# The pass over node rows moved into the sort's blocks of a graph-transformer layer

### Which function is being tuned?

```python
xn = _layernorm(x, axis=-1)
x = x + _L0_gnn_ref(xn, edge_index, ...) + _L0_mix_ref(xn[None], ...)[0]
x = x + _L0_ffn_ref(_layernorm(x, axis=-1)[None], ...)[0]

# _L0_gnn_ref
h = features @ W_layer.T + b_layer
a1 = (h @ w_a1.T + b_a1)[:, 0]
a2 = (h @ w_a2.T + b_a2)[:, 0]
v = jax.nn.leaky_relu(a1[row] + a2[col], negative_slope=LEAKY_SLOPE)
# softmax of v over the edges of each row, then
out = jax.ops.segment_sum(att[:, None] * h[col], row, num_segments=n)

# _L0_mix_ref, with feature map elu + 1 on q and k
q = feature_map(x @ wq + bq); k = feature_map(x @ wk + bk); v = x @ wv + bv
kv = jnp.einsum('blhd,blhe->bhde', k, v); k_sum = jnp.sum(k, axis=1)
out = (q kv) / (q k_sum + 1e-06) @ wo + bo
```

### Which lines change?

The pass over the 50 node tiles no longer follows the sort: its tiles are "units" that sit in the sort's blocks 2 to 13, four or five to a block. On TensorE a unit follows ranks of the sort, and a block's second half is put in place behind the ranks of the next block's third group of the four. The statistics run on VectorE in blocks 0 and 1, where also the list of items is made (now with one matmul). In a unit ScalarE normalises, copies the turned rows, splits the keys and copies the table rows; GpSimd adds the two parts of the key features and sums them, between its scatters; the biases enter by a bf16 matmul of three rows. The queries are no longer made there. The turned rows are stored instead, and the loop over items loads them and makes the query features itself: per item four matmuls, two pairs of VectorE operations and one exponential. The output bias of the linear attention enters by a matmul in the loop and no longer by GpSimd.

```diff
...
-        q_store = nc.dram_tensor("query_features", [T, 128, DC * R], F32, kind="Internal").ap()
+        xn_store = nc.dram_tensor("normalised_turned", [T, 128, DC * R], F32, kind="Internal").ap()
...
+            FIRST = 2
+            STARTS_AT, ROW_STEPS = 256, 10
+            UNITS = [[] for _ in range(NB)]
+            for t in range(T):
+                UNITS[FIRST + min(t * (NB - FIRST) // T, NB - FIRST - 1)].append(t)
...
+                    for t in range(T):
+                        u = t % 2
+                        sp.wait_ge(xnT_done, t + 1)
+                        sp.dma_start(xn_store[t:t + 1].rearrange("c p f -> (c p) f"),
+                                     xnT[:, u].rearrange("p c r -> p (c r)")).then_inc(xnT_out[u], 16)
+                        sp.wait_ge(h_done, t + 1)
+                        sp.dma_start(table[t * R:(t + 1) * R, :], ht[:, u, 0:TW]).then_inc(table_out[u], 16)
...
+                    def scatter(n, c):
+
+                        if c == 0:
+                            pool.wait_ge(slots_ready, n + 1)
+                            pool.wait_ge(edges_ready, 2 * n + 2)
                         u = n % 2
-                        pool.wait_ge(slots_ready, n + 1)
-                        pool.wait_ge(edges_ready, 2 * n + 2)
-                        for c in range(GC):
-                            pool.indirect_dma_start(
-                                groups, bass.IndirectOffsetOnAxis(ap=slot_buf[:, u, c:c + 1], axis=0),
-                                edge_buf[:, u, c * GS:(c + 1) * GS, :].rearrange("p k w -> p (k w)"), None
-                            ).then_inc(scattered[u], 16)
+                        pool.indirect_dma_start(
+                            groups, bass.IndirectOffsetOnAxis(ap=slot_buf[:, u, c:c + 1], axis=0),
+                            edge_buf[:, u, c * GS:(c + 1) * GS, :].rearrange("p k w -> p (k w)"), None
+                        ).then_inc(scattered[u], 16)
+
+                    def k_features(t):
+
+                        u = t % 2
+                        pool.wait_ge(ke_done, t + 1)
+                        if t >= 2:
+                            pool.wait_ge(kx_psum, t - 1)
+                            pool.wait_ge(acc_done, t - 1)
+                        pool.tensor_tensor(ks[:, u, :], re[:, u, 0, :], re[:, u, 1, :], ALU.add).then_inc(ks_done, 1)
+                        pool.wait_ge(ks_done, t + 1)
+                        if t >= 1:
+                            pool.wait_ge(acc_done, t)
+                        pool.tensor_tensor(ks_sum, ks_sum, ks[:, u, :], ALU.add).then_inc(acc_done, 1)
+
+                    for m in range(1, NB + 1):
+                        units = UNITS[m] if m < NB else []
+                        c = 0
+                        for i, t in enumerate(units):
+                            k_features(t)
+                            for _ in range(2 if i < 3 else 0):
+                                scatter(m - 1, c)
+                                c += 1
+                        for c in range(c, GC):
+                            scatter(m - 1, c)
...
-                        pool.wait_ge(xn_done, t + 1)
-                        pool.tensor_tensor(X[:, t, :], X[:, t, :], bo, ALU.add).then_inc(bo_added, 1)
...
-                            pe.wait_ge(selected, g - 1)
+                            pe.wait_ge(chosen, g - 1)
...
-                    def put(n):
-
-                        if n >= 2:
-                            pe.wait_ge(edges_ready, 2 * n - 2)
-                        to = bank[6 + n % 2][:, 0:128]
-                        for h in range(2):
-                            pe.wait_ge(moved_made, 3 * (2 * n + h + 1))
-                            for j in range(HW):
-                                mm = pe.matmul(to, part_hot[:, h, j, :], moved[:, h, j, :], start=h == 0 and j == 0,
-                                               stop=h == 1 and j == HW - 1)
-                            mm.then_inc(placed_psum, 1)
+                    def put(n, h):
+
+                        pe.wait_ge(moved_made, 3 * (2 * n + h + 1))
+                        to = bank[1][:, 128 * (n % 2):128 * (n % 2 + 1)]
+                        for j in range(HW):
+                            mm = pe.matmul(to, part_hot[:, h, j, :], moved[:, h, j, :], start=h == 0 and j == 0,
+                                           stop=h == 1 and j == HW - 1)
+                        mm.then_inc(placed_psum, 1)
...
+                    def turn(t):
+
+                        pe.wait_ge(xn_done, t + 1)
+                        if t:
+                            pe.wait_ge(kr_done, 2 * t)
+                        for c in range(DC):
+                            mm = pe.transpose(bank[0][:, c * R:(c + 1) * R], xn[:, t % 4, c * 128:(c + 1) * 128],
+                                              ident[0:R, 0:R])
+                        mm.then_inc(xnT_psum, 1)
+
+                    def key_products(t):
+
+                        pe.wait_ge(ks_done, t + 1)
+                        for c in range(DC):
+                            mm = pe.matmul(bank[6][:, c * D:(c + 1) * D], ks[:, t % 2, c * 128:(c + 1) * 128], xn[:, t % 4, :],
+                                           start=t == 0 and c == 0, stop=t == T - 1, skip_group_check=True)
+                        mm.then_inc(kx_psum, 1)
+
+                    def unit(t):
+
+                        if t == 0:
+                            pe.wait_ge(WT_done, 1)
+                            pe.wait_ge(row_done, ROW_STEPS)
+                            pe.wait_ge(va_done, 3)
+                            turn(0)
+                        u = t % 2
+                        pe.wait_ge(xnT_done, t + 1)
+                        pe.matmul(bank[0][0:R, D:2 * D], ones3, row3[:, BK_AT:BK_AT + D], start=True, stop=False)
+                        for c in range(DC):
+                            mm = pe.matmul(bank[0][0:R, D:2 * D], xnT[:, u, c, :], wk[:, c, :], start=False, stop=c == DC - 1)
+                        mm.then_inc(k_psum, 1)
+                        if t:
+                            pe.wait_ge(a12_done, t)
+                        pe.matmul(bank[7][0:R, 0:D + 3], ones3, row3[:, 0:D + 3], start=True, stop=False)
+                        for c in range(DC):
+                            mm = pe.matmul(bank[7][0:R, 0:D + 3], xnT[:, u, c, :], WT[:, c, :], start=False, stop=c == DC - 1)
+                        mm.then_inc(h_psum, 1)
+                        if t >= 2:
+                            key_products(t - 2)
+                        if t < T - 1:
+                            turn(t + 1)
...
+                    block_starts(0)
                     for n in range(NB):
-                        block_starts(n)
-                        for g in range(GPB * n + 2, min(GPB * n + GPB + 2, NB * GPB)):
-                            ranks(g)
-                        put(n)
-                    pe.wait_ge(edges_ready, 2 * NB)
-                    pe.wait_ge(weights_in, 16 * 15)
-
+                        ranks(GPB * n + 2)
+                        if n:
+                            put(n - 1, 1)
+                        ranks(GPB * n + 3)
+                        for t in UNITS[n][0:1]:
+                            unit(t)
+                        if n + 1 < NB:
+                            ranks(GPB * n + 4)
+                            ranks(GPB * n + 5)
+                        if n == 0:
+                            items()
+                        if n == 1:
+                            table_weights()
+                        for t in UNITS[n][1:-1]:
+                            unit(t)
+                        if n + 1 < NB:
+                            pe.wait_ge(moved_made, 3 * (2 * n + 1))
+                            block_starts(n + 1)
+                        put(n, 0)
+                        for t in UNITS[n][-1:]:
+                            unit(t)
+                    put(NB - 1, 1)
+                    for t in range(T - 2, T):
+                        key_products(t)
...
+                    def normalise(t):
+
+                        if t >= 4:
+                            act.wait_ge(kx_psum, t - 3)
+                        act.activation(xn[:, t % 4, :], X[:, t, :], ACT.Identity, bias=shift[:, t:t + 1],
+                                       scale=rstd[:, t:t + 1]).then_inc(xn_done, 1)
+
+                    def turned(t):
+
                         act.wait_ge(xnT_psum, t + 1)
-                        act.copy(xnT[:, u].rearrange("p c r -> p (c r)"), bank[0][:, 0:DC * R]).then_inc(xnT_done, 1)
-
-                    def k_and_q(t, u, ahead):
-                        if ahead:
-                            act.wait_ge(q_psum, t)
-                            turned(t + 1, 1 - u)
-                        act.wait_ge(km_done, t + 1)
-                        act.activation(km, km, ACT.Exp).then_inc(ke_done, 1)
-                        act.wait_ge(q_done, t)
```

(132 more changed lines are left out.)

433 lines of the change are left out of this document (174 added, 259 removed).

### What does the profiler show before the change?

The page is one execution under the profiler, slowest core; times in us unless marked ns, Lnnn a source line. Parts: engine busy times, 40 slices in busy tenths (PEclk is TensorE's granted clock), DMA queues, the critical chain, the costliest instruction groups (busy, mean ns, idle before and its releaser), DMA issues. The chain is left out here.

```text
span 2031.4 us, 28833 instructions
## 1 busy us (share of the span) xinstructions
PE 1497.9 (74%) x8525; PEld 1175.0 (58%) x8525; DVE 1424.6 (70%) x4324; ACT 628.8 (31%) x1738; POOL 1080.7 (53%) x1147
## 2 busy tenths in 40 slices
PE   5555555348878758887888877887877878887699
PEld 3333333247767636666666666666666666665477
DVE  7888888865555538777777777877777778776244
ACT  0000000024344315444444444444444445442000
POOL 0245555501111057777777777777777777771000
PEclk8666666579999959888889899989998999989689
DMA  9500000001111134444444444444444444451622
GB/s 118 93 3 4 3 4 3 3 21 47 48 47 47 44 97 118 116 126 118 118 121 123 117 117 121 119 117 117 128 117 117 116 123 119 120 146 37 237 83 73
DMA packets 118495, 180.08 MB, mean 89 GB/s; under 512 B 41704, under 2 KB 90395, under 8 KB 118364
## 3 DMA queue, kind: packets, MB, share of 16 engines
q0 software_dynamic: 44384, 113.26, 21.7%
q1 hardware_dynamic: 62891, 45.40, 10.4%
q10 hardware_dynamic: 11088, 19.87, 2.6%
HBM read 143.16 MB, written 35.29 MB: 88 GB/s over the span
## 5 line engine op out<-in xcount | busy, mean ns | idle before, releaser
L978 POOL DMA_INDIRECT big<-node_table,rest x850 | 853.2, 1004 | 243.9 <-issue 231.2
L1049 PE MATMUL psum<-big 128*125 128x257 f32 x1700 | 460.4, 431 | 107.1 <-DVE big L1511 107.1
L1049 PEld LDWEIGHTS psum<-big 128*125 128x125 f32 x1700 | 360.0, 217 | 179.2 <-DVE big L1511 114.0
L1183 ACT ACTIVATE rest<-big,rest 128x125 f32<-128x125 bf16 x850 | 268.3, 490 | 184.4 <-DVE rest L1459 184.4
L321 POOL DMA_INDIRECT edge_groups<-rest x112 | 170.7, 1524 | 188.8 <-DVE rest L691 159.0
L1511 DVE TENSOR_SCALAR big<-big,rest 128x125 f32<-128x125 bf16 x850 | 173.6, 294 | 0.0
L342 POOL TENSOR_TENSOR X<-X,big 125x256 f32<-125x256 f32 x50 | 31.8, 638 | 260.5 <-DVE rest L778 260.5
L400 PE MATMUL psum<-rest 128*128 128x128 f16 x784 | 84.7, 304 | 111.7 <-DVE rest L676 111.7
L400 PEld LDWEIGHTS psum<-rest 128*128 128x128 f16 x784 | 78.5, 143 | 123.6 <-issue 82.0
L1077 PE MATMUL psum<-rest,big 125*128 125x126 f32 x416 | 72.0, 326 | 91.9 <-DVE big L1430 91.7
L1466 DVE TENSOR_REDUCE rest<-rest 128x125 f32<-128x2125 f32 x50 | 118.3, 2367 | 30.4 <-ACT rest L1183 30.4
(11 more groups left out here) (377 smaller groups left out, 2793.3 us busy)
## 6 DMA issues: line engine op xcount, KB each, us to landing
big<-node_table,rest POOLq DMA_INDIRECT x850
slice_weights<-rest ACTq DMA_DIRECT2D x52, 252.0 KB, 3.0
big<-slice_weights ACTq DMA_DIRECT2D x25, 252.0 KB, 7.0
big<-slice_weights SPq DMA_DIRECT2D x25, 252.0 KB, 6.7
node_table<-rest SPq DMA_DIRECT2D x50, 126.0 KB
query_features<-rest SPq DMA_DIRECT2D x50, 125.0 KB, 2.0
rest<-query_features SPq DMA_DIRECT2D x50, 125.0 KB, 2.5
out_dram<-rest SPq DMA_DIRECT2D x50, 125.0 KB
```

Source lines behind the costliest of these rows:

```text
L978: pool.indirect_dma_start(Gt[:, u, q * TW:(q + 1) * TW], None, table, bass.IndirectOffsetOnAxis(ap=item[:, u, 2 * q:2 * q + 1], axis=0)).t ...
L1049: mm = pe.matmul(bank[bAgg][0:R, 0:D + 1], P[:, u, q, :], Gt[:, u, q * TW:q * TW + D + 1], start=q == 0, stop=q == Q - 1)
L1183: act.activation(V[:, :, q], O[:, u, q, 0:R], ACT.Copy, scale=score[:, u, q:q + 1]).then_inc(s_v, 1)
```

### How long did it take before?

| what | value |
|---|---|
| median of 3 runs | 2029.47 us (2029.36 to 2030.31) |
| the profiled execution's own time | 2033.18 us |
| its span | 2031.4 us |
| busy TensorE (PE) | 1497.9 us, 74% |
| busy VectorE (DVE) | 1424.6 us, 70% |
| busy ScalarE (ACT) | 628.8 us, 31% |
| busy GpSimd (POOL) | 1080.7 us, 53% |

### Faster or slower?

The kernel now needs 13.7% less time.

| | before | changed |
|---|---|---|
| median, us | 2029.89 | 1751.85 (1744.93 to 1756.06) |
| ratio | | 0.8626, 95% interval 0.8596 to 0.8656 |
| span of the profiled execution, us | 2031.4 | 1754.3 |

What follows compares the result with a forecast made beforehand. VectorE was taken to pace the sort before, TensorE its blocks with units after, and GpSimd the loop. The sum 2029 - 310 + 35 + 30 + 8 = 1792 us was given as 1788, range 1735 to 1835 us.

Steps and rivals of the forecast that it cites:

- The node pass with item list and statistics leaves the path, 310 us: Between sort and mixing chain: node pass of 50 tiles, 270 us, with item list and statistics 310 us, all removed.
- Statistics and flags cost VectorE about 35 us in blocks 0 and 1: Sort blocks 0 and 1: the change adds about 35 us of statistics and flags on VectorE.
- TensorE takes over the pace of the other 12 blocks, at 25 us each, 30 us more in all: Sort blocks with units: TensorE sets the pace instead of VectorE, 23 us becoming about 25, some 30 us over 12 blocks.
- The estimate of TensorE's work: Per block: 4.2 units at 3.4 us, 14 us; sort work shrinking from 12.6 to about 8; bubble 0.6 us a unit.
- The loop grows by about 8 us: Loop over items: GpSimd's gathers set the pace, VectorE gets four more operations of about 0.3 us; about 8 us more.

### Why was the prediction right, and where its sum was off?

The prediction gave 1788 us, in a range of 1735 to 1835, and the changed kernel took 1751.85 us: the right way, inside the range, 36 us too slow. Term by term:

- *The node pass with item list and statistics leaves the path, 310 us.* It did, and this is the main cause of the gain. From the last block of the sort to the first gather of the loop it was 356.1 us and is 48.9 us, 307.2 us less. With the 50 units (the node tiles) put behind the sort again the kernel took 1910.6 us: 159 us come from the overlap with the sort. The other 119 us come from a lighter pass (3.5 us a unit by itself, against 5.4 us a tile before, some 95 us by these figures), from the statistics and the item list moved into the sort, and from the earlier release of the banks that hold the ranks, below; no run splits all of the 119.
- *Statistics and flags cost VectorE about 35 us in blocks 0 and 1.* These two blocks of the sort grew from 47.9 to 76.1 us, by 28.2 us. The prediction doesn't say what the 35 us are made of. The 50 statistics took 25.3 us in the kernel before, in a loop over the tiles, and take 16.5 us written out; these 8.8 us are enough for the difference of 6.8.
- *TensorE takes over the pace of the other 12 blocks, at 25 us each, 30 us more in all.* This step failed. The blocks (from one start of VectorE's step for the places to the next) stayed at 23.6 us, against 23.85 before; the sum of blocks 2 to 12 fell by 3 us. VectorE kept the pace: with both bias matmuls of each unit run three times TensorE was busy 183.9 instead of 171.4 of 195 us, and the kernel took 1750.9 us, no more than without. The estimate of TensorE's work was near (its timeline shows a unit of 3.7 us with its wait for ScalarE, where 4.0 us were assumed), and TensorE still stood idle for 23.6 of 195 us in the blocks with units, 2.8 us a block.
- *The same step passed over a part of the diff that makes the sort itself faster.* TensorE may start a group of ranks when VectorE has multiplied the group two before it, no longer when it has summed it too. In the kernel before this one word alone gave 2007.0 us, a ratio of 0.9872 (0.9850 to 0.9894); taken back in the changed kernel it cost 22.6 us (1773.1 against 1750.4). It removes one of the two waits for ranks that VectorE had in each block, and gives about as much as the units cost there. With it taken back the blocks lasted 25.3 us, close to the 25 that were forecast, but by luck: TensorE was busy 168.3 of 195 us and VectorE waited 26.2 us for ranks that were started late. The units' cost is not zero: with the units put behind the sort the blocks of the changed kernel last 21.8 us, and the sort ends 18 to 21 us sooner than in two runs with them, 0.4 us a unit.
- *The loop grows by about 8 us.* The gathers took 4.2 us more and what follows them 4.1 us more. That this is 8 us is luck: over all the kernels run here the gathers took 1109 to 1121 us, and with the query work done twice 1109.1, less than the 1115.9 of the kernel before, so that the growth is not told from the spread of the runs. The reason given, that GpSimd's gathers set the loop's pace and VectorE's wait for them has room, stands: with the query work done twice the kernel took 1746.6 us, and VectorE still waited 24.4 us for gathers in 500.
- *The second half of a block, put in place behind the next block's third group of ranks,* was given no price in the prediction, and it has none. Put back to its own block it left the changed kernel at 1746.9 us; brought alone into the kernel before it gave a ratio of 0.9998 (0.9984 to 1.0012).

So the sort's last block came 21.8 us later, where 65 us were expected, 43 us less: 28.2 us for blocks 0 and 1, less 3 us in the blocks with units and 3.4 us ahead of the first block. The removed part was 2.8 us smaller than said. That is the 40 us between the sum of 1792 us and the measured time. The time still lies in the range because the step that failed was priced at only 30 us.

What the blocks with units are made of is shown in part. In a block of 22.9 us VectorE's four multiplies of the spread take 1.42 instead of 1.085 us each, 1.3 us together, and it waits about 1 us for scatters that GpSimd issues late. When GpSimd's sum of the key features was left to the products that TensorE makes anyway, that wait was gone and the blocks lasted 21.7 us; the kernel took 1730.7 us. With a block's second half put back to its own block the wait was nearly gone too (1.3 instead of 8.9 us in 195), but VectorE was busy 7.7 us longer and the block was no shorter. What the higher clock of TensorE does for the sort with units stays open. With the units behind the sort, blocks of both kinds stand side by side: one whose rank matmuls all lasted 0.31 us took 20.6 us, and one in which six of 24 lasted 0.47 to 0.50 us and 28 matmuls of the placement 2.41 instead of 1.79 us took 22.0. But 20 filler matmuls a block in the kernel before lifted the mean clock only from 0.64 to 0.77, not where the ranks run, and left its time as it was (0.9999).

### What carries over to other kernels?

Before an engine is called the new pace-setter of a loop, add work to it alone and see whether the loop grows: TensorE at 88% busy beside VectorE at 92% had room for more. A change that bundles several edits should be priced edit by edit; here the new place of a block's second half was worth nothing and an earlier release of a buffer, one word, 1.3%. Work moved to an idle engine still takes from the busy one what they share: look for operations that last longer beside it and for transfers that it now issues late.

### What did the runs show of the hardware?

VectorE and GpSimd slowed one another. VectorE's multiply of two on-chip f16 operands (128x1792) took 1083 to 1087 ns in the kernel before, and 1079 to 1640 in the changed kernel. Their lines (shortest, median and longest in ns), before and changed:

```profile
L676 DVE TENSOR_TENSOR rest<-rest,big x56: 1083/1085/1087, 62.5 to 378.8; 128x1792 f16<-128x1792 f16 x56
```

```profile
L742 DVE TENSOR_TENSOR rest<-rest,big x56: 1079/1606/1640, 59.1 to 403.1; 128x1792 f16<-128x1792 f16 x56
```

The 1420 ns are a mean of two kinds. Of the 32 multiplies of the changed kernel between 150 and 345 us, the five that ran beside no add of GpSimd took 1079 or 1080 ns, though TensorE worked beside all five, GpSimd issued scatters beside three and ScalarE worked beside two. The 13 that had adds beside them for nearly all of their time took 1617 to 1640, and of the 14 between, seven took 1085 to 1089 and seven 1606 to 1615. With GpSimd's sum of the key features left to TensorE's products, which leaves GpSimd one add a unit, 18 multiplies without an add took 1078 to 1081 and 18 with one 1615 to 1624. That is why taking one of the two adds away moved the mean only to 1349. With the units behind the sort, and so no adds in it, all 56 took 1084 to 1087 ns. Two pairs of multiplies of the changed kernel, the first in block 0, where GpSimd had nothing to do, the second beside two adds:

```profile
59.14 2.09 DVE L742 TENSOR_TENSOR rest<-rest,big 128x1792 f16<-128x1792 f16 x2
...
283.70 3.15 DVE L742 TENSOR_TENSOR rest<-rest,big 128x1792 f16<-128x1792 f16 x2
```

```profile
282.70 1.67 POOL L349 TENSOR_TENSOR big<-big 125x256 f32<-125x256 f32 x1
284.45 1.45 POOL L353 TENSOR_TENSOR rest<-rest,big 125x256 f32<-125x256 f32 x1
```

GpSimd's add of 125x256 f32 took 721 ns at the least and 2512 ns at the most, as its line in the changed kernel shows:

```profile
L349 POOL TENSOR_TENSOR big<-big x50: 721/736/2512, 129.3 to 405.3; 125x256 f32<-125x256 f32 x50
```

The Trainium skill says in its GPSIMD Engine Reference, under Specifications, that GpSimd shares its interfaces to on-chip memory with VectorE and contends with VectorE instructions that have two inputs there. The trace agrees, with the numbers just given; and VectorE's multiply of ranks, one input of which lies in TensorE's banks (128x700), took 870 to 886 ns in the changed kernel, with an add beside it or not, and 876 to 885 before. The contention was not seen at every pair: VectorE's 128x3584 step, with both inputs in on-chip memory, took 2012 to 2022 ns in 15 of 16 cases, six of them with an add beside it, and 2550 once.

In the blocks of the sort the mean granted clock of TensorE was 0.64 where TensorE was busy 105.7 of 195 us, a mix of its two levels (1.2 and 2.4 GHz), and 0.97 where the units had it busy 171.4, nearly always the upper level. The sort's own rank matmuls of 350 columns last 0.50 us in most of a block of the kernel before (57 of 204 between 150 and 345 us last 0.31 to 0.32) and 0.31 to 0.32 us, all 204 of them, in the changed kernel.
